# The norm's small operations: the mean subtracted in the scaling, epsilon added on VectorE

### What does this kernel compute?

```python
Qh, Kh, Vh = heads(Q @ W_Q), heads(K @ W_K), heads(V @ W_V)
scores = einsum('bhqd,bhkd->bhqk', Qh, Kh) / sqrt(64) + mask     # mask: -1e9 above the diagonal
out = einsum('bhqk,bhkd->bhqd', softmax(scores), Vh).merge_heads() @ W_O
x = Q + out
mu, var = mean(x, -1), mean((x - mu) ** 2, -1)
return (x - mu) * rsqrt(var + 1e-5) * ln_gamma + ln_beta
```

### What does the change do?

Before, GpSimd made the negated mean and the variance plus epsilon in two 128x1 operations of its own, then took the power, then added the negated mean and multiplied in one operation. Now the scaling operation subtracts the mean as the statistics have it, and VectorE adds epsilon right behind the aggregate, waiting for the aggregate's result. The sum has one cell for each parity of the tile, and the constants of -1 and epsilon are gone.

```diff
-        minus_one = sb("minus_one", [P, 1], F32)
-        eps = sb("eps", [P, 1], F32)
...
-        neg_mean = sb("neg_mean", [P, 1], F32)
-        var_eps = sb("var_eps", [P, 1], F32)
+        var_eps = sb("var_eps", [P, 2, 1], F32)
...
             def statistics(n, par):
                 dve.wait_ge(zeroed, 1)
                 dve.wait_ge(bn_done, n + 1)
                 nc.vector.bn_aggr(mean_var[:, par, :], bn_raw[:, par, :]).then_inc(stats_done, 1)
+                dve.wait_ge(stats_done, n + 1)
+                nc.vector.tensor_scalar(var_eps[:, par, :], mean_var[:, par, 1:2], LN_EPS, None, ALU.add).then_inc(ln_small, 1)
...
-            nc.gpsimd.memset(minus_one[:], -1.0)
-            nc.gpsimd.memset(eps[:], LN_EPS)
             nc.gpsimd.memset(minus_half[:], -0.5).then_inc(consts, 1)
...
             def deviation(n, par):
-                pool.wait_ge(stats_done, n + 1)
-                nc.gpsimd.tensor_tensor(var_eps[:], mean_var[:, par, 1:2], eps[:], ALU.add).then_inc(ln_small, 1)
                 pool.wait_ge(ln_small, n + 1)
-                nc.gpsimd.tensor_tensor(rstd[:], var_eps[:], minus_half[:], ALU.pow).then_inc(ln_rstd, 1)
+                nc.gpsimd.tensor_tensor(rstd[:], var_eps[:, par, :], minus_half[:], ALU.pow).then_inc(ln_rstd, 1)
 
             def norm(n, half, par):
-                pool.wait_ge(stats_done, n + 1)
-                nc.gpsimd.tensor_tensor(neg_mean[:], mean_var[:, par, 0:1], minus_one[:], ALU.mult)
                 deviation(n, par)
                 pool.wait_ge(consts, 5)
                 pool.wait_ge(ln_rstd, n + 1)
-                nc.gpsimd.tensor_scalar(z[:], y[par][:], neg_mean[:], rstd[:], ALU.add, ALU.mult).then_inc(ln_z, 1)
+                nc.gpsimd.tensor_scalar(z[:], y[par][:], mean_var[:, par, 0:1], rstd[:], ALU.subtract, ALU.mult).then_inc(ln_z, 1)
```

### Where does the old version spend its time?

The page is one execution under the profiler, slowest core; times in us unless marked ns, Lnnn a source line. Parts: engine busy times, 40 slices in busy tenths (PEclk is TensorE's granted clock), DMA queues, the critical chain, the costliest instruction groups (busy, mean ns, idle before and its releaser), DMA issues.

```text
span 304.5 us, 7366 instructions
## 1 busy us (share of the span) xinstructions
PE 296.4 (97%) x1924; PEld 270.4 (89%) x1924; DVE 218.6 (72%) x574; ACT 249.2 (82%) x1227; POOL 215.4 (71%) x331
## 2 busy tenths in 40 slices
PE   7999999999999999999999999999999999999992
PEld 8999898999999988999999998999999989999982
DVE  3777897776666996666666976666668976666684
ACT  4999798988887798888887788899885987878770
POOL 1678733988887547888885777988885576666754
PEclk9999999999999999999999999999999999999999
DMA  7950000111111011111111101111111111111000
GB/s 213 343 176 3 3 0 24 58 43 52 53 52 41 29 55 55 54 52 52 53 52 52 53 22 54 50 38 49 52 52 54 53 53 54 52 51 31 25 31 34
DMA packets 18764, 17.67 MB, mean 58 GB/s; under 512 B 1840, under 2 KB 18736, under 8 KB 18736
## 3 DMA queue, kind: packets, MB, share of 16 engines
q1 hardware_dynamic: 18736, 17.36, 18.6%
HBM read 13.16 MB, written 4.19 MB: 57 GB/s over the span
## 4 chain that ended last, share of the span: by engine, by line
PE 91%; ACT 3%; DVE 2%; issue 1%; POOL 1%; POOLq 0%; DVEq 0%
PE o_bank L419 35%; PE s_bank L388 33%; PE t_bank L407 11%; PE s_bank L299 2%; PE t_bank L299 2%; PE s_bank L305 1%; PE t_bank L328 1%; PE t_bank L375 1%; ACT probs L510 1%; PE o_bank L299 1%; ACT vo_all L494 1%; PE s_bank L328 1%; PE o_bank L375 1%; DVE neg_max L721 1%; PE o_bank L328 1%
## 5 line engine op out<-in xcount | busy, mean ns | idle before, releaser
L510 ACT ACTIVATE probs<-s_bank,neg_max 128x77 f32<-128x77 f32 x512 | 160.1, 348 | 40.6 <-DVE neg_max L721 40.4
L896 POOL TENSOR_TENSOR probs<-probs,inv_sum 128x462 f32<-128x462 f32 (+1 forms) x94 | 85.6, 923 | 54.5 <-DVE inv_sum L726 54.5
L388 PE MATMUL s_bank<-a_room,xt 128*128 128x462 f32 (+1 forms) x576 | 121.1, 355 | 0.0
L510 ACT ACTIVATION_READ_ACCUMULATOR probs<-s_bank,neg_max 128x1 f32 x512 | 116.9, 228 | 0.0
L419 PE MATMUL o_bank<-vo_room,pt 128*128 128x256 f32 (+1 forms) x640 | 115.9, 335 | 0.1
L419 PEld LDWEIGHTS o_bank<-vo_room,pt 128*128 128x128 f32 x640 | 101.3, 188 | 15.0 <-ACT pt L518 0.5
L388 PEld LDWEIGHTS s_bank<-a_room,xt 128*128 128x128 f32 x576 | 94.7, 189 | 5.8 <-issue 0.2
L721 DVE TENSOR_REDUCE neg_max<-s_bank 128x6 f32<-128x462 f32 (+1 forms) x96 | 55.4, 577 | 12.6 <-PE s_bank L388 12.0
L726 DVE RECIPROCAL inv_sum<-exp_sum 128x6 f32<-128x6 f32 (+1 forms) x96 | 17.4, 181 | 52.6 <-ACT probs L510 52.6
L659 DVE TENSOR_TENSOR pt<-t_bank,pt 128x512 fp32r<-128x512 f32 (+1 forms) x96 | 51.6, 593 | 0.0
L518 ACT ACTIVATE pt<-t_bank 128x512 fp32r<-128x512 f32 (+1 forms) x96 | 44.1, 547 | 1.1 <-PE t_bank L407 1.1
(11 more groups left out here) (95 smaller groups left out, 252.0 us busy)
## 6 DMA issues: line engine op xcount, KB each, us to landing
xt_raw<-in_x_t_dram SPq DMA_DIRECT2D x32, 128.0 KB, 2.0
x_res<-in_x_dram SPq DMA_DIRECT2D x32, 128.0 KB, 2.0
out_dram<-o_tile SPq DMA_DIRECT2D x32, 128.0 KB, 1.7
raw_k<-in_L_xattn_W_K_dram SPq DMA_DIRECT2D x4, 256.0 KB, 4.7
raw_q<-in_W_Q_t_dram SPq DMA_DIRECT2D x4, 256.0 KB, 6.3
raw_v<-in_L_xattn_W_V_dram SPq DMA_DIRECT2D x4, 256.0 KB, 6.8
raw_o<-in_L_xattn_W_O_dram SPq DMA_DIRECT2D x4, 256.0 KB, 7.3
ctx_raw<-in_ctx_t_dram SPq DMA_DIRECT2D x1, 308.0 KB, 3.1
```

The source lines that it names most:

```text
L388: last = nc.tensor.matmul(s_bank[s][:, 0:hi - lo], xt[par][:, st, c, :], a_rows[:, bass.ds(a_slot(b, mv) * ND + c, 1), lo:hi].rearrange("p ...
L510: last = nc.scalar.activation(probs[par][:, h * LK:(h + 1) * LK], s_bank[s][:, (h - h0) * LK:(h - h0 + 1) * LK], ACT.Exp, bias=neg_max[:, ...
L896: nc.gpsimd.tensor_tensor(view, view, inv_sum[:, par, h0:h1].unsqueeze(2).to_broadcast([P, h1 - h0, LK]), ALU.mult).then_inc(scaled, 1)
```

### What were the times without the change?

| | |
|---|---|
| Median of 3 runs | 306.42 us (305.94 to 309.0) |
| The profiled execution: its own time, its span | 306.46 us, 304.5 us |
| TensorE matmul busy | 296.4 us (97%), granted clock 0.998 |
| ScalarE busy | 249.2 us (82%) |
| VectorE busy | 218.6 us (72%) |
| GpSimd busy | 215.4 us (71%) |
| Chain that ended last | PE 91%, ACT 3%, DVE 2%, issue 1%, POOL 1% |

### What did the forecast say?

The prediction took TensorE to bound the kernel wherever the change acts. Its terms, loop 0 and end between -0.1 and +0.1 us, gave 306.4 us, range 305.6 to 307.4.

### Faster or slower?

Run time went up by 1.3%.

| | before | after |
|---|---|---|
| Median | 306.33 us (6 runs, 305.85 to 309.0) | 310.53 us (6 runs, 309.93 to 310.85) |
| Ratio after to before | | 1.0133, 95% interval 1.0112 to 1.0154 |
| Profiled execution, its span | 306.46 us, 304.5 us | 310.38 us, 308.4 us |
| TensorE matmul busy | 296.4 us | 298.5 us |
| VectorE busy | 218.6 us | 224.8 us |

A forecast was written before the change was run, and what follows sets the result against it.

The forecast's parts named there:

- Two 128x1 operations go, 0.3 to 0.4 us a tile: GpSimd's norm: two operations of 0.19 us removed per tile, 0.3 to 0.4 us with spacing, the gain going into idle time.
- GpSimd's scalings are in time already, so moving them moves no TensorE instruction: Loop: scalings of banks 1 and 2 end at 206.23 us, transposes needing them begin at 206.38; earlier scalings save nothing.
- TensorE hardly waits, one gap of 0.3 us, so it is the limit wherever the change acts: Loop, 60 to 296 us: only less TensorE work would save time, and that work doesn't shrink.
- The add delays VectorE by 0.2 us, and ScalarE's waiting absorbs it: VectorE, each tile: 0.2 us later conversions and bank 2 maximum, absorbed by ScalarE's waits of over 1 us a tile.
- The end is unchanged within 0.1 us: Kernel's end: adding epsilon, 0.19 us on GpSimd, becomes about as long on VectorE; change between -0.1 and +0.1 us.
- The way to slower that was named: VectorE's 0.2 us reaches TensorE through last exponentials and bank 2's scaling, 31 tiles: up to 6 us; slower by over 1%: 4%.

The follow-up runs named there:

- the mean's part of the change, alone: Kernel before, with the mean subtracted in GpSimd's scaling operation; GpSimd still adds epsilon, VectorE has no new operation: 309.27 us against 306.39, ratio 1.0094.
- the epsilon part, alone: Changed kernel, with GpSimd again negating the mean and adding it in the scaling operation; VectorE adds epsilon: 308.36 us against 306.58, ratio 1.0055.

### Why was the prediction wrong?

The prediction was 306.4 us, within 305.6 to 307.4; measured were 310.53 us, 1.33% slower (interval 1.12 to 1.54%). The main cause is that GpSimd's scaling operation takes 1,226 ns with a subtraction in it and took 560 ns with an addition. With nothing but that subtraction made an addition (the sign of the mean is then left out), the changed kernel took 308.38 us in place of 310.53, 2.15 us less; the mean's part of the change, alone, gave 309.27 us against 306.39, +2.9 us, with a norm 0.26 us longer than the changed kernel's. The second cause is the wait that VectorE's new add needs, placed last in its batch loop: the epsilon part, alone, gave 308.36 us against 306.58, and the kernel before with nothing but such a wait 308.03. The two parts alone sum to 4.7 us and give 4.2 together. Below, a step is the time from the start of one tile's score matmuls on TensorE to the next tile's; a batch is eight tiles, and VectorE's outer loop does one batch a round.

- **Two 128x1 operations go, 0.3 to 0.4 us a tile.** Right as far as it goes: GpSimd's stretch between two scalings lost 0.4 us. But the operation that took over the mean was not priced at all; it was taken to cost what it had. It grew by 0.67 us, and the stretch became 0.25 us longer, 4.37 us for 4.12. This step failed first. That the kind of operation and not its operand does it was shown by the changed kernel with the subtraction made an addition: 559 ns.
- **GpSimd's scalings are in time already, so moving them moves no TensorE instruction.** True of the steady step that was read, and of most steps: 7.90 to 7.92 us before, 7.89 to 7.96 after, one of 8.01. It was not true of the steps behind a batch's end, which this reading left out. The second step there took 8.10 to 8.16 us before the change, above the steady 7.9, and 7.90 to 7.95 with epsilon's part alone, whose norm is 0.28 us shorter: TensorE did follow GpSimd there. With the mean's part alone, the chain behind the first batch's end ran through the power, the scaling operation and the scaling of the last bank on GpSimd to the tile's last six transposes. Lengthening the norm cost 0.23 to 0.35 us in each of these steps and 0.34 and 0.22 us in two steps at the beginning. By these steps I estimate that a shorter norm would have saved about 0.2 us at each of three batch ends; no run has it without VectorE's add.
- **TensorE hardly waits, one gap of 0.3 us, so it is the limit wherever the change acts.** This read the matmuls' row alone. The same view has a row of TensorE's weight loads with 1.3 us in four waits, and three of them (0.22, 0.24 and 0.27 us) stand in the second steps behind a batch's end, ahead of the six transposes that need GpSimd's last scaling. With epsilon's part alone, where the norm is shorter, none of the three is left. The distances between the starts of equal groups show the same steps as stretched, and also the first ones, 7.97 to 8.01 us, without a listed wait.
- **The add delays VectorE by 0.2 us, and ScalarE's waiting absorbs it.** The size was right, 0.22 us (the work behind the aggregate starts 0.31 us after it, before 0.09), and in the steady steps it was absorbed: with the add on VectorE and the fast scaling operation they stayed at 7.90 to 7.95 us. At a batch's end neither held. The statistics are the loop body's last work there, and at the two ends where the loop goes round again the next operation came 0.78 and 0.75 us behind the aggregate's start in place of 0.09; at the third, where the loop is left, 0.38. The wait for the aggregate kept the loop's control from running early. The wait alone, without any add, made it 0.77, 0.74 and 0.37 us and cost 1.45 us, and each of TensorE's three steps there grew by as much as VectorE was late (0.67, 0.63 and 0.27 us): nothing absorbed it. With the statistics of that tile moved ahead of one subtraction of 0.69 us the gap closed, and 310.5 became 309.7 us. With both causes taken away (the addition in the scaling operation, and those statistics moved) 307.0 us was left against 306.39; the first step behind each batch's end was 0.2 to 0.3 us longer than before, which fits the add itself.
- **The end is unchanged within 0.1 us.** Right: from the last tile's aggregate to the last operation's start were 1.28 us (300.54 to 301.82) and 1.30 (304.46 to 305.76).
- **The way to slower that was named**, VectorE's delay in every tile reaching TensorE through the last exponentials, up to 312 us, isn't what happened: the steps that carry the loss are eight of some thirty. With the wait alone the chain went from the maximum of the first bank, not the last, through ScalarE's exponentials and its conversion of the transposed probabilities to TensorE.

What stays open: why a subtraction is slow on GpSimd where an addition isn't. The runs show the times of the two and not what the engine does in them.

### What carries over to other kernels?

Price an operation that changes its kind as a new one, even if shape, operands and engine stay: two operations of 0.19 us were taken away here, and their neighbour grew by 0.67. Read slack at the tightest step of a loop nest, which is that at the outer loop's seam, and there by the distance between equal starts and by the waits of TensorE's weight loads as well as of its matmuls. Don't let a loop body end with a wait for its own engine's last result; put independent work behind it, as the subtraction of 0.69 us here, so that the loop's control runs under that work.

### What did the hardware show that was not expected?

- GpSimd, 128x256 f32, with two scalars a partition: add and multiply 555 to 560 ns, subtract and multiply 1,226 ns, in every kernel of either kind. Reading the mean from the statistics or from a tile of its own made no difference (559 ns both).
- VectorE's sequencer ran the loop's control 0.7 us ahead of the datapath, and a wait for the engine's own last result stopped it from doing so: 0.60 us of idle time at the loop's edge with the wait alone where the loop goes round again, put down by the profile to TensorE, whose scores were there in time, and 0.20 us where the loop is left. The Trainium skill, in "Perfetto Trace Analysis", section "Sequencer Loop", describes the sequencer as reading one instruction after another, queueing those for the engine and executing control itself; the trace agrees: with no wait in the way, the loop's pieces at 108.99 and 109.06 us ran ahead of the queued aggregate at 109.83.
